# Transformer block on one core: sums of the value matmuls turned by VectorE's 32 x 32 block transposes instead of TensorE, and the feed-forward pieces laid anew over a chunk

### What is the reference?

```
q, k, v = split(x @ w_qkv)                     # 16 heads of 8
q, k = rope(rmsnorm(q) * q_scale), rope(rmsnorm(k) * k_scale)
a = softmax(q @ k^T / sqrt(8)) @ v
x = layernorm(x + a @ w_proj + b_proj)
h = silu(x @ w1^T * s1) * (x @ w2^T * s2)      # 128 -> 512
h = gelu(h @ h1^T * t1)                        # 512 -> 512
h = gelu(h @ h2^T * t2)                        # 512 -> 512
y = layernorm(x + h @ w3^T * s3)               # 512 -> 128
```

### Which lines change?

VectorE's block transpose reads the PSUM bank of sums and turns each 32 x 32 block, so that a head's tokens lie along 32 partitions and its 8 sums and its denominator along a block's columns. VectorE divides at once, in SBUF. After the fourth group a second block transpose turns the attention back into the projection's operand; the rows of the projection's weights are ordered on the host to suit. TensorE's transposes of both kinds and their five uses of the mixing bank a chunk are gone. The last chunk does the same in two halves. The slots of the feed-forward's pieces are laid anew, the first gelu session takes four tiles singly and the second two pairs, each tile's split has a slot of its own, and the value matmuls are held at eight steps instead of five.

```diff
-MIX_FIRST = 4
-MIX_CHUNK = 25
-CHAIN_CHUNK = 25
+MIX_FIRST = 1
+MIX_CHUNK = 20
+CHAIN_CHUNK = 29
-UP_SLOTS = (16, 18, 22, 24, 26, 28, 30, 33)
-GATE_STEPS = (10, 12, 14, 16)
-GATE_SLOTS = (23, 28, 32, 36)
-HIDDEN_SLOTS = ((36, 37, 40, 41), (46, 48, 50, 51))
-GELU_STEPS = (20, 25)
-GELU_TILES = ((0, 1, 2), (3,))
+UP_SLOTS = (14, 16, 18, 20, 22, 24, 27, 28)
+GATE_STEPS = (8, 10, 12, 15)
+GATE_SLOTS = (21, 26, 32, 32)
+HIDDEN_SLOTS = ((33, 36, 40, 42), (44, 48, 51, 52))
+GELU_STEPS = (20, 26)
+GELU_TILES = (((0,), (1,), (2,), (3,)), ((0, 1), (2, 3)))
-HELD_STEPS = (19, 20, 25, 28, 30)
-SPLIT_SLOTS = (42, 52)
-X_SLOT, DOWN_SLOT, Y_SLOT = 13, 57, 60
-O3_SLOT, ATTN_SLOT, PROJ_SLOT = 3, 5, 7
-O_SLOTS = (19, 43, 53)
+HELD_STEPS = (2, 14, 18, 19, 20, 22, 25, 29)
+SPLIT_SLOTS = ((42, 42, 42, 43), (52, 52, 54, 55))
+X_SLOT, DOWN_SLOT, Y_SLOT = 12, 56, 59
+PROJ_SLOT = 5
...
-            def o_transpose(base, c, g):
+            def project(base, c):
                 bank = mix(base)
-                pe.wait_ge(o_copied, 4 * c + g + 1)
+                pe.wait_ge(attn_turned, c + 1)
                 for i in range(TILES):
-                    mm = pe.transpose(bank[:, i * P:(i + 1) * P], oT[:, g % 2, i * P:(i + 1) * P], ident[:])
-                mm.then_inc(mix_ready, 1)
-
-            def project(base, c, stage):
-
-                bank = mix(base)
-                if stage == 0:
-                    pe.wait_ge(attn_ready, 4 * c + 4)
-                    for i in range(TILES):
-                        mm = pe.transpose(bank[:, i * P:(i + 1) * P], attn[:, i, :], ident[:])
-                else:
-                    for i in range(TILES):
-                        mm = pe.matmul(bank[:, i * P:(i + 1) * P], attnT[:, i * P:(i + 1) * P], wp[:], start=True, stop=True)
+                    mm = pe.matmul(bank[:, i * P:(i + 1) * P], attnT[:, i * P:(i + 1) * P], wp[:], start=True, stop=True)
                 mm.then_inc(mix_ready, 1)
...
-            def copy_o(c, g):
+            def turn_o(c, g):
+
                 dve.wait_ge(pv_done, KT * (4 * c + g + 1))
-                nc.vector.tensor_copy(oT[:, g % 2, :], ps[:, O_BANK, :]).then_inc(o_copied, 1)
-
-            def normalise(base, cb, g):
-
-                n = mixed(base)
-                bank = mix_bank.rearrange("p (t h r) -> p t h r", t=TILES, h=HG)
-                link(nc.vector.reciprocal(rden[:], bank[:, :, :, HD]), cb)
-                dst = attn[:, :, g * 32:(g + 1) * 32].rearrange("p t (h d) -> p t h d", h=HG)
-                nc.vector.tensor_tensor(dst, bank[:, :, :, 0:HD], rden[:, :, :, None].to_broadcast([P, TILES, HG, HD]),
-                                        ALU.mult).then_inc(mix_free, 1)
-                dve.wait_ge(mix_free, base + n + 1)
-                dve.nop().then_inc(attn_ready, 1)
+                nc.vector.transpose(o_tok[:, g % 2, :], ps[:, O_BANK, :]).then_inc(o_copied, 1)
+                dve.wait_ge(o_copied, 4 * c + g + 1)
+
+            def normalise(cb, g, blocks=slice(0, BLOCKS)):
+
+                o = o_tok[:, g % 2, :].rearrange("p (b r) -> p b r", r=32)[:, blocks]
+                link(nc.vector.reciprocal(rden[:, blocks], o[:, :, HD]), cb)
+                n = blocks.stop - blocks.start
+                return nc.vector.tensor_tensor(attn[:, blocks, g * HD:(g + 1) * HD], o[:, :, 0:HD],
+                                               rden[:, blocks, None].to_broadcast([P, n, HD]), ALU.mult)
+
+            def turn_attention(c, cb):
+
+                turn_o(c, NG - 1)
+                link(normalise(cb, NG - 1), cb)
+                nc.vector.transpose(attnT, attn[:].rearrange("p b r -> p (b r)")).then_inc(attn_turned, 1)
+                dve.wait_ge(attn_turned, c + 1)
...
             dve.wait_ge(pv_done, KT * NG * NCH)
+            a_tok = attn[:].rearrange("p b r -> p (b r)")
             for hf in range(2):
-                nc.vector.tensor_copy(half_of(oT[:, (NG - 1) % 2, :], hf), half_of(ps[:, O_BANK, :], hf)).then_inc(last_given, 1)
-            for hf in range(2):
-                dve.wait_ge(last_ready, R_O + hf + 1)
-                bank = ps[:, hf, 0:HC].rearrange("p (t h r) -> p t h r", t=HT, h=HG)
-                tiles = slice(hf * HT, (hf + 1) * HT)
-                link(nc.vector.reciprocal(rden[:, tiles], bank[:, :, :, HD]), cb)
-                nc.vector.tensor_tensor(attn[:, tiles, (NG - 1) * 32:NG * 32].rearrange("p t (h d) -> p t h d", h=HG), bank[:, :, :, 0:HD],
-                                        rden[:, tiles, :, None].to_broadcast([P, HT, HG, HD]), ALU.mult).then_inc(last_given, 1)
-            for hf in range(2):
-                dve.wait_ge(last_ready, R_ATTN + hf + 1)
-                nc.vector.tensor_copy(half_of(attnT, hf), ps[:, 2 + hf, 0:HC]).then_inc(last_given, 1)
+                blocks = slice(hf * BLOCKS // 2, (hf + 1) * BLOCKS // 2)
+                link(nc.vector.transpose(half_of(o_tok[:, (NG - 1) % 2, :], hf), half_of(ps[:, O_BANK, :], hf)), cb)
+                link(normalise(cb, NG - 1, blocks), cb)
+                nc.vector.transpose(half_of(attnT, hf), half_of(a_tok, hf)).then_inc(last_given, 1)
...
-        "w_proj": a["attn_w_proj"],
+        "w_proj": a["attn_w_proj"][rows_of],
```

More of the change, by code:

```diff
@@ L27 @@
 STEPS = NG * KT
+BLOCKS = CH // 32
 PARTS = 2
@@ L55, with gelu_count @@
 KEEP_WARM = (14, 6)
-UP_SLOTS = (16, 18, 22, 24, 26, 28, 30, 33)
-GATE_STEPS = (10, 12, 14, 16)
-GATE_SLOTS = (23, 28, 32, 36)
-HIDDEN_SLOTS = ((36, 37, 40, 41), (46, 48, 50, 51))
-GELU_STEPS = (20, 25)
-GELU_TILES = ((0, 1, 2), (3,))
+UP_SLOTS = (14, 16, 18, 20, 22, 24, 27, 28)
[4 more added lines that the diff above has]
+GELU_TILES = (((0,), (1,), (2,), (3,)), ((0, 1), (2, 3)))
+ACTS = HM + len(GELU_TILES[0]) + len(GELU_TILES[1])
 REDUCE_SLOT = 22
 FLAG_SLOT = 40
-HELD_STEPS = (19, 20, 25, 28, 30)
-SPLIT_SLOTS = (42, 52)
-X_SLOT, DOWN_SLOT, Y_SLOT = 13, 57, 60
-O3_SLOT, ATTN_SLOT, PROJ_SLOT = 3, 5, 7
-O_SLOTS = (19, 43, 53)
+HELD_STEPS = (2, 14, 18, 19, 20, 22, 25, 29)
+SPLIT_SLOTS = ((42, 42, 42, 43), (52, 52, 54, 55))
+X_SLOT, DOWN_SLOT, Y_SLOT = 12, 56, 59
+PROJ_SLOT = 5
+def gelu_count(layer, i):
+    return HM + sum(len(GELU_TILES[n]) for n in range(layer)) + i + 1
 def wait(eng, sem, count):
@@ L123, in build @@
         parts = sb("parts", [P, 2, PARTS, 2 * CH], F32R)
-        oT = sb("oT", [P, 2, CH], F32)
-        rden = sb("rden", [P, TILES, HG], F32)
-        attn = sb("attn", [P, TILES, P], F32)
+        o_tok = sb("o_tok", [P, 2, CH], F32)
+        rden = sb("rden", [P, BLOCKS], F32)
+        attn = sb("attn", [P, BLOCKS, 32], F32)
         r1 = sb("r1", [P, TILES, P], F32)
@@ L154, in build @@
         MT = HG * KT
-        a_flat = attn[:].rearrange("p t c -> p (t c)")
+        a_flat = attn[:].rearrange("p b r -> p (b r)")
         neg_max, max_res, max_parts = a_flat[:, 0:MT], a_flat[:, MT:2 * MT], a_flat[:, 2 * MT:5 * MT]
-        max_row = oT[0:MPARTS * MT, 0, 0:P // 2].bitcast(BF16)
-        part16 = oT[:, 1, 0:MT // 2].bitcast(BF16)
+        max_row = o_tok[0:MPARTS * MT, 0, 0:P // 2].bitcast(BF16)
+        part16 = o_tok[:, 1, 0:MT // 2].bitcast(BF16)
         ps = ctx.enter_context(nc.psum_tensor("ps", [P, 8, CH], F32))
@@ L195, in build @@
         mix_free = sem("mix_free")
-        attn_ready = sem("attn_ready")
+        attn_turned = sem("attn_turned")
         var1 = sem("var_eps_ready")
@@ L236, in build @@
         block = ctx.enter_context(nc.Block())
-        R_O, R_ATTN, R_PROJ, R_X, R_DOWN, R_Y = 0, 2, 4, 6, 8, 9
-        G_O, G_ATTN, G_ATTN_T, G_X, G_SPLIT, G_Y = 0, 2, 4, 6, 8, 10
+        R_PROJ, R_X, R_DOWN, R_Y = 0, 2, 4, 5
+        G_ATTN, G_X, G_SPLIT, G_Y = 0, 2, 4, 6
         HT = TILES // 2
@@ L524, in ffn_at @@
             def ffn_at(base, c, slot, passes):
[L526 to L529, removed]
                 if slot == PROJ_SLOT:
-                    project(base, c, 1)
+                    project(base, c)
                 if slot == X_SLOT:
@@ L561, in chunk @@
                         ffn_at(base, c - 1, 2 * step + 1, passes)
-                    if 2 * step + 1 in O_SLOTS:
-                        o_transpose(base, c, O_SLOTS.index(2 * step + 1))
                     if not passes and 2 * step == FLAG_SLOT:
@@ L608, in last_chunk @@
                 values(c, STEPS - 1)
-                turned(G_O, 0, lambda i: oT[:, (NG - 1) % 2, i * P:(i + 1) * P])
-                turned(G_ATTN, 2, lambda i: attn[:, i, :])
                 for hf in range(2):
-                    pe.wait_ge(last_given, G_ATTN_T + hf + 1)
+                    pe.wait_ge(last_given, G_ATTN + hf + 1)
                     for i in range(HT):
@@ L730, in gate @@
             def gate(c, m):
-                act.wait_ge(pre_ready, 8 * c + m + 1)
+                act.wait_ge(pre_ready, ACTS * c + m + 1)
                 nc.scalar.activation(act_o[:, m * CH:(m + 1) * CH], pre_a[:, m * CH:(m + 1) * CH], ACT.Tanh, scale=0.5).then_inc(act_done, 1)
             def gelu(c, layer):
```

(33 more changed lines are left out.)

### What does the profiler show before the change?

How to read it: one execution, slowest core, us unless ns; L and a number is a source line. 1 busy time by engine, 2 the same in 40 slices (tenths; PEclk the granted TensorE clock), 3 DMA queues, 4 the chain that set the end, 5 groups by cost and what they waited for, 6 DMA issues and landing times.

```text
span 405.0 us, 6322 instructions
## 1 busy us (share of the span) xinstructions
PE 349.7 (86%) x2157; PEld 142.6 (35%) x2157; DVE 200.0 (49%) x397; ACT 306.3 (76%) x341; POOL 19.5 (5%) x21
## 2 busy tenths in 40 slices
PE   7976588888799988989999889988999889889990
PEld 2532112122133244443323244533332445335760
DVE  1799815201044653453354725354447453647864
ACT  1566489999988968789899968698899597881530
POOL 2310000000010000000110000001100000011001
PEclk9999689999999999999999999999999999999996
DMA  7988923113023030030403200302130200000001
GB/s 230 347 337 279 384 100 94 34 60 92 23 71 94 3 92 0 2 92 2 118 3 89 88 4 0 92 0 78 40 92 0 92 0 0 0 1 26 2 0 31
DMA packets 16201, 31.33 MB, mean 77 GB/s; under 512 B 1522, under 2 KB 5106, under 8 KB 16178
## 3 DMA queue, kind: packets, MB, share of 16 engines
q1 hardware_dynamic: 15938, 30.23, 23.2%
q0 software_dynamic: 240, 0.79, 0.5%
HBM read 19.21 MB, written 9.44 MB: 71 GB/s over the span
## 4 chain that ended last, share of the span: by engine, by line
issue 81%; PE 5%; DMA 5%; DVE 3%; POOL 2%; SPq 2%; ACT 1%; POOLq 0%; DVEq 0%; ACTq 0%
PE ps L588 4%; DMA out_y<-rope 3%; DMA xb<-in_x_n 2%; POOL rs L381 2%; PE ps L626 1%; DVE rope L870 1%; PE ps L601 0%; ACT ffn L766 0%; DVE stats L1046 0%; POOL rs L397 0%; PE ps L606 0%; DVE r L1044 0%; DVE rope L1056 0%; SPq L266 0%; SPq L259 0%
## 5 line engine op out<-in xcount | busy, mean ns | idle before, releaser
L728 ACT ACTIVATE probs<-ps 128x1024 f32<-128x1024 f32 x256 | 241.2, 1049 | 40.2 <-PE ps L436 40.2
L449 PE MATMUL ps<-probs,va 128*9 128x512 f32 x1024 | 133.1, 603 | 17.5 <-ACT probs L728 15.7
L436 PE MATMUL ps<-qa,ka 32*128 32x512 f32 x512 | 77.9, 502 | 14.3 <-ACT probs L728 10.0
L436 PEld LDWEIGHTS ps<-qa,ka 32*128 32x128 f32 x512 | 31.4, 184 | 102.3 <-ACT probs L728 60.5
L906 DVE TENSOR_SCALAR ffn<-ps,col 128x512 f32<-128x512 f32 x36 | 27.0, 750 | 70.6 <-PE ps L508 56.2
L508 PE MATMUL ps<-g_hi,w_hi 128*128 128x512 f32 x108 | 45.3, 420 | 5.1 <-DVE ffn L906 5.1
L508 PE MATMUL ps<-g_lo,w_hi 128*128 128x512 f32 x108 | 42.4, 393 | 0.0
L449 PEld LDWEIGHTS ps<-probs,va 128*9 128x9 f32 x1024 | 16.9, 89 | 62.8 <-ACT probs L728 38.4
L844 DVE COPY oT<-ps 128x512 f32<-128x512 f32 x15 | 10.4, 690 | 34.9 <-PE ps L449 34.9
L508 PEld LDWEIGHTS ps<-g_hi,w_hi 128*128 128x128 f32 x108 | 20.2, 187 | 18.2 <-DVE ffn L906 10.2
L877 DVE TENSOR_TENSOR g_lo<-ffn,g_hi 128x512 fp32r<-128x512 f32 x36 | 24.9, 693 | 1.2
(11 more groups left out here) (113 smaller groups left out, 303.0 us busy)
## 6 DMA issues: line engine op xcount, KB each, us to landing
ka<-k_scr SPq DMA_DIRECT2D x16, 512.0 KB, 4.2
qa<-q_scr SPq DMA_DIRECT2D x16, 256.0 KB, 4.1
q_scr<-parts SPq DMA_DIRECT2D x6, 512.0 KB, 6.3
k_scr<-parts SPq DMA_DIRECT2D x6, 512.0 KB, 5.9
va<-v_all SPq DMA_DIRECT2D x16, 144.0 KB, 4.5
ffn<-in_h SPq DMA_DIRECT2D x2, 1024.0 KB, 8.6
xT<-in_x_t SPq DMA_DIRECT2D x4, 256.0 KB, 6.1
q_scr<-rope SPq DMA_DIRECT2D x2, 512.0 KB, 7.8
```

What stands on the lines that cost most here:

```text
L436: mm = pe.matmul(s_tile(u)[:, i, :], ka[rows, slot, kt * P:(kt + 1) * P], qa[rows, slot, :], start=True, stop=not shifted)
L449: mm = pe.matmul(ps[32 * h:32 * h + VW, O_BANK, :], va[:, g % 2, kt, h, :], probs[:, step % 4, h, :], start=(kt == 0), stop=(kt == KT - 1))
L728: nc.scalar.activation(probs[:, step % 4, 2 * pair:2 * pair + 2, :], s_tile(u), ACT.Exp).then_inc(exp_done, 1)
```

### How fast was the old version?

| | |
|---|---|
| time, median of 3 | 407.46 us (406.59 to 408.19) |
| profiled execution | 406.76 us, span 405.0 us |
| TensorE busy | 349.7 us (86%) |
| ScalarE busy | 306.3 us (76%) |
| VectorE busy | 200.0 us (49%) |
| mean granted clock of TensorE | 0.979 of full speed |

### What happened to the run time?

Faster: a run takes 3.3% less time than it did.

The kernel took 394.1 us (393.1 to 395.2, four runs) against 407.8 us for the kernel before, now the median of four; the ratio is 0.967 (0.964 to 0.971), 13.7 us less. The profiled execution took 395.17 us, span 393.5 us.

What follows compares the result with a forecast made beforehand. TensorE was taken to set the pace in most stretches of the three feed-forward chunks. Savings of 3 to 4 us a chunk, some 11 us for three, and 0.5 us at the end gave 396.5 us, range 389 to 404.

Steps and rivals of the forecast that it cites:

- some 11 us and 0.5 us: Forecast savings: some 11 us over the three chunks carrying feed-forward, and 0.5 us at the end.
- Three to four us a chunk: Net saving forecast for each of the three chunks carrying feed-forward, after what is lost again.
- chunk 0: First chunk, said to be bound by ScalarE and to gain nothing.
- largest term: Each feed-forward chunk: 3.3 us of TensorE's transposes and five mixing-bank stops of about 0.25 us go, some 4.5 us.
- worst where hidden layers bunch: In the chunks: TensorE sets the pace in most stretches, most where hidden matmuls stand together; new places spread them.
- The strongest way to the other side: Eight held steps: ScalarE lacks probability buffers or waits in gelu sessions, 4 us a chunk more than saved, 412 us; slower 0.08.
- Splitting the three-tile gelu: ScalarE in each feed-forward chunk: single gelus instead of the three-tile one (1.49 us) cost about 0.4 us.
- Pricing the block transpose by the copy: VectorE: five block transposes replace five copies of 0.69 us; even at twice that, VectorE, half idle, holds them.
- The end: After the last chunk: two round trips to TensorE go, VectorE's halves run in series; 0.5 us saved.

### Why was the prediction right, and where its steps were not?

**The total was right: 396.5 us forecast, 394.1 us measured, inside 389 to 404.** (The terms as written, some 11 us and 0.5 us off 407.5, give 396.0.) Three to four us a chunk were forecast and 3.9 measured (84.7 to 80.8 us). The sum behind it was put together wrongly, so that the total came so close is partly luck: it lacks 4 to 5 us that the clock took, 1.6 us that chunk 0 gave, and the condition under which its largest term holds.

**The main cause is that the two parts of the change need each other.** (A chunk has 32 steps, numbered from 0, of two slots each; the mixing bank is the one PSUM bank that all pieces of the feed-forward and the projection share.) VectorE's transposes alone made the kernel slower (409.4 beside 407.4 us), the new places alone changed nothing (407.5), both together took 13.7 us away. Added up, the parts come to +2 us, so the interplay is worth about 16 us. TensorE's clock is only a small part of that: with the idle spells filled with unused matmuls the transposes alone took 4.8 us away (402.9 beside 407.7) and both parts 18.4 us (389.05 beside 407.4). The new places alone, with the clock full anyway, gave nothing, so 13.6 us of interplay are left.

- *The new places without the new transposes* shorten step 18, where two hidden pieces stood together, from 5.4 to 2.3 us, as the prediction's "worst where hidden layers bunch" has it, and lose it again. The turned sums hold the mixing bank until VectorE has made the splits, 1.6 us in step 22 (with that turn moved elsewhere the step went from 3.9 back to 2.3 us). The projection still waits for two trips to TensorE, and steps 1 to 15 are 3.4 us longer than with both parts. That this wait is what those 3.4 us are is not shown; no run took it apart.
- *The new transposes without the new places* take away 1.2 us of steps and lose 0.9 us in step 16, because VectorE's division now stands ahead of the last up piece; the new places finish the up layer before that step. Two of the five turns had lain in ScalarE's gelu sessions, where TensorE had nothing else to do; without them the clock fell behind the second session in all three chunks, and once in step 18. Where the clock stayed full, in steps 19 to 27 of chunk 2, the kernel took 31.2 us for 31.3 before, without those two turns. With the spells filled a chunk was 84.55 us, 0.2 below before: in the old places most of the freed time was off the critical path.

**The step that failed** is the reason given for the largest term: 3.3 us of TensorE's transposes and five stops of about 0.25 us in the mixing bank, "some 4.5 us a chunk", were taken as time saved because TensorE sets the pace in most stretches. In the old places that removal was worth 0.2 us a chunk with the clock held up, and cost 1.7 us without (84.72 to 86.45 us). With the new places already there it was worth 4.1 us (84.85 to 80.79 us a chunk), and 5.1 with the spells filled as well (79.75 us). So the term's size holds only together with the places. The stops were also not all alike: in the new places with TensorE's turns a single one, before the second hidden layer, was 1.40 us of TensorE's time. A busy share of 91% and a wait for the logits matmuls said who is waited for on average, not in which steps; the turns at slots 43 and 53 lay in steps of 1.82 us, which ScalarE's two exponentials fill alone.

**Held steps.** The strongest way to the other side, that eight held steps starve ScalarE, for 412 us, was wrong in sign: with the old five the changed kernel took 401.4 us, 7.3 more, and its chunks are 2.5 us longer. Its 412 us does not follow from its own price either: 4 us more in each of three chunks would be about 419 us.

**Gelu.** Splitting the three-tile gelu was put at 0.4 us a chunk for ScalarE. Its gelu work in the three chunks went from 12.7 to 12.9 us, 0.07 a chunk: four tiles singly keep it busy 2.30 us where three together and one took 2.12, but the second session's two pairs take 2.00 us. The waits before gelus fell from 5.7 to 2.1 us in all.

**VectorE.** Pricing the block transpose by the copy was right: 716 ns beside 692 ns for 128 x 512. The Trainium skill, "VectorE: DVE Perf Modes", section "The three transpose paths", says that VectorE turns separate 32 x 32 blocks and never a whole 128 x 128. The kernel is built on just that, dividing in the blocked layout and ordering the projection's rows to suit, and the trace's 716 ns is for sixteen blocks in each of the four partition groups.

**Chunk 0**, which carries no feed-forward, was to gain nothing because ScalarE bounds it. Its three steps with a turn lost about 0.5 us each, 1.6 us.

**The end**, the feed-forward of chunk 3 alone, was to gain 0.5 us. The first residual sum does come 0.5 us sooner, but TensorE stands idle meanwhile (busy 0.86 instead of 2.33 us), its granted clock falls (0.86 up to the residual sum and 0.81 from there to the up layer, 1.00 in both before), and the up layer starts 9.74 instead of 9.03 us after the last value sums. With six unused matmuls put into the gap it starts after 8.51 us.

**What the prediction had no term for: the clock.** It fell in step 28 of chunks 2 and 3, 1.6 us each, and at the end, 1.2 us; 4.4 us in all in the traces. Unused matmuls put into those spells brought the changed kernel from 394.1 to 389.05 us.

### What carries over to other kernels?

Before counting work taken from a busy engine as time, find the steps in which it lies: here two of five pieces lay in the shadow of another engine, and the other three saved 1.2 us a chunk, of which the new order on VectorE took 0.9 back, until the pieces around them had moved. Change the pieces and their places together, and when one part alone shows nothing, try it with the other before dropping it. Where work leaves a spell in which TensorE waits anyway, look at the granted clock just behind that spell.

### What did the runs show of the hardware?

Spells in which TensorE waited for ScalarE, 1.59 us in chunk 2 of the changed kernel and 1.56 us in the run of the new places with two of TensorE's turns moved, were followed by a granted clock of one half (0.50 to 0.54 over the windows behind them), and fp32r matmuls of 128 x 512 took 0.63 instead of 0.39 us. A spell of 1.56 us in chunk 1 of the changed kernel was not (1.00), so whether it comes differs from one place to the next, and no run here shows why. The Trainium skill, "TensorE: Matmul & The Clock Gate", section "What's actually happening", says that the gate passes half or all of the clock by how busy the engine has lately been. The windows of chunk 2 agree, with 0.53 behind the idle spell and 1.00 where six bf16 matmuls, 1.47 us together, filled it; the 1.00 of chunk 1 is not explained by them.

VectorE's block transpose reads PSUM at a copy's price: 716 ns for 128 x 512 float32 from PSUM, 711 ns from SBUF.
